# Residual, text and constant transfers of 93, 77 and 94 partitions, each made as two transfers

## What was changed

Each of the four kinds of transfer is cut along its partitions into two: 93 into 80 and 13, 77 into 64 and 13, 94 into 80 and 14. The semaphore targets follow the number of parts. Nothing else differs.

```diff
--- before.py
+++ after.py
@@ -41,6 +41,7 @@
 FH = F // 2
 FT = F // 128
 ROWS_IN = 8
+PARTS = [slice(0, N - N % 16), slice(N - N % 16, N)]
 
 
 def clear(nc, sems):
@@ -147,6 +148,7 @@
 
     GB = 8
     NG = B // GB
+    TXT = [slice(0, 64), slice(64, N - NP_TOK)]
     PER = 3
     BANKS = 7
     SQ = 4
@@ -196,14 +198,15 @@
                     load(s)
                     if s == PER + 1:
                         following.load(sp)
-                sp.dma_start(G.h[NP_TOK:N, :, 0:D], txt).then_inc(S["txt_in"], 16)
+                for part in TXT:
+                    sp.dma_start(G.h[NP_TOK:N, :, 0:D][part], txt[part]).then_inc(S["txt_in"], 16)
                 for s in range(NG):
                     sp.wait_ge(S["h_done"], s + 1)
                     sp.dma_start(h0[s * 128:(s + 1) * 128], ho[s][:]).then_inc(S["out_there"], 16)
                     sp.wait_ge(S["out_there"], 16 * (s + 1))
                     sp.dma_start(G.h[0:NP_TOK, s * GB:(s + 1) * GB, 0:D],
                                  h0[s * 128:(s + 1) * 128].rearrange("(b n) d -> n b d", n=NP_TOK)).then_inc(S["stored"], 16)
-                sp.wait_ge(S["txt_in"], 16)
+                sp.wait_ge(S["txt_in"], 16 * len(TXT))
                 sp.wait_ge(S["stored"], 16 * NG)
 
             @block.scalar
@@ -822,7 +825,8 @@
             def _(sp):
                 if layer == 0:
                     sp.wait_ge(S["gates"], 1)
-                sp.dma_start(rows.rearrange("(n b) d -> n b d", n=N), G.h).then_inc(rows_out, 16)
+                for part in PARTS:
+                    sp.dma_start(rows.rearrange("(n b) d -> n b d", n=N)[part], G.h[part]).then_inc(rows_out, 16)
                 weights.load(sp)
 
             @block.scalar
@@ -1159,7 +1163,7 @@
                                             bass.IndirectOffsetOnAxis(G.fetch_row[:, i:i + 1].bitcast(U32), 0))\
                         .then_inc(got[i % FETCH], 16)
 
-                pool.wait_ge(G.rows_out[layer], 16)
+                pool.wait_ge(G.rows_out[layer], 16 * len(PARTS))
                 for i in range(FETCH):
                     fetched(i)
                 for i in range(AHEAD):
@@ -1191,6 +1195,7 @@
     ROOT = float(ZL) ** 0.5
     S3W, S2W = CHUNKS * NK, CHUNKS * LR
     LANES = ROWS_IN
+    EDGE = [slice(0, 80), slice(80, NK)]
     with ExitStack() as ctx:
         sb, sem = allocator(nc, ctx)
         names = ("weights_in", "setup", "dve_chain", "var", "rstd", "xn", "xT_ps", "xT", "f_ps", "f", "lm", "lk",
@@ -1244,10 +1249,12 @@
                                  (wo0[:], A["wo"][0:D0]), (wo1[:], A["wo"][D0:D + 1]),
                                  (sw0[:], A["sw"][0:D0]), (sw1[:], A["sw"][D0:D + 1]),
                                  (rootw[:], A["rootw"]), (real[:], A["real"]), (side[:], A["side"]),
-                                 (dmask[:], A["dmask"]), (flat(v[0]), A["vinit"]), (flat(v[1]), A["vinit"])):
+                                 (dmask[:], A["dmask"]),
+                                 *((flat(v[i])[part], A["vinit"][part]) for i in range(2) for part in EDGE)):
                     sp.dma_start(dst, src).then_inc(S["weights_in"], 16)
                 for i, (dst, src) in enumerate(token_rows):
-                    sp.dma_start(dst, src).then_inc(rows_in[i], 16)
+                    for part in PARTS:
+                        sp.dma_start(dst[part], src[part]).then_inc(rows_in[i], 16)
 
             @block.vector
             def _(dve):
@@ -1260,7 +1267,7 @@
                     dve.memset(bank[:], 0.0)
                 dve.memset(colmax[:], 0.0)
                 dve.memset(most[:], 0.0)
-                dve.wait_ge(S["weights_in"], 16 * 14)
+                dve.wait_ge(S["weights_in"], 16 * (12 + 2 * len(EDGE)))
                 dve.tensor_scalar(wqk0[:, :, 0, :], wqk0[:, :, 0, :], 0.5 * SCALE, None, ALU.mult)
                 dve.tensor_scalar(wqk1[:, :, 0, :], wqk1[:, :, 0, :], 0.5 * SCALE, None, ALU.mult)
                 for i in range(3):
@@ -1376,7 +1383,7 @@
                         landmark_values(g - 1)
                     if 0 <= g + 7 < B:
                         if (g + 7) % (B // LANES) == 0:
-                            dve.wait_ge(rows_in[(g + 7) // (B // LANES)], 16)
+                            dve.wait_ge(rows_in[(g + 7) // (B // LANES)], 16 * len(PARTS))
                         norm_stats(dve, link, G.h[:, g + 7, 0:D], st[(g + 7) % 4], mv[(g + 7) % 4], N, S["var"])
                     if 0 <= g + 6 < B:
                         dve.wait_ge(S["rstd"], g + 7)
```

## The computation

```python
h = tok(x, gamma, beta, w, b)                        # (64, 16, 192): patches, layer norm, projection
h = jnp.concatenate([h, txt], axis=1)                # (64, 93, 192)
h = h + attention_0(layernorm(h), ...)               # 12 heads of 16, scores and weights mixed between heads
h = h + experts_0(layernorm(h), ...)                 # top-1 of 8 experts, capacity 930, width 768, gelu
h = h + attention_1(layernorm(h), ...)               # 64 landmarks, pseudo-inverse in 6 iterations
h = h + experts_1(layernorm(h), ...)                 # top-1 of 8 experts, no capacity
```

## Baseline

| what | value |
|---|---|
| time, median of 3 (lowest to highest) | 3017.8 us (3007.92 to 3022.14) |
| profiled execution, its own time | 3010.78 us |
| its span | 3008.7 us |
| busy: TensorE / VectorE / ScalarE / GpSimd | 2646.7 / 2001.7 / 1300.7 / 621.3 us |
| bytes moved, mean rate | 259.33 MB, 86 GB/s |
| `rows<-h`, two transfers | 4557.0 KB each |
| `h<-h` in the landmark stage, eight transfers | 569.6 KB each |
| `h<-txt`, one transfer | 3696.0 KB |
| `l_v<-a_vinit`, two transfers | 149.8 KB each |
| patch stage: VectorE's last result starts, takes | 119.68 us, 0.42 us |
| patch stage: the last store of new rows, and their reload, are issued | 124.01 us, 126.31 us |
| first route: VectorE's last result starts, takes | 1070.46 us, 0.21 us |
| first route: last weight transfer's issue starts, takes | 1071.52 us, 1.51 us |
| first experts: first gather starts | 1074.70 us |

### Its profile

The page is one execution under the profiler, slowest core; times in us unless marked ns, Lnnn a source line. Parts: engine busy times, 40 slices in busy tenths (PEclk is TensorE's granted clock), DMA queues, the critical chain, the costliest instruction groups (busy, mean ns, idle before and its releaser), DMA issues. The chain is left out here.

```text
span 3008.7 us, 107149 instructions
## 1 busy us (share of the span) xinstructions
PE 2646.7 (88%) x45628; PEld 2411.6 (80%) x45628; DVE 2001.7 (67%) x5037; ACT 1300.7 (43%) x3306; POOL 621.3 (21%) x1018
## 2 busy tenths in 40 slices
PE   6689999999997569973999999799999999944998
PEld 6677777777776459972999998799999999944997
DVE  7467777777774645542888888677777777742342
ACT  5345555555553024431666666333333333302443
POOL 1112222222221235530111110000000000023553
PEclk9889999999997579996999999799999999857999
DMA  7322333233332255631111111211111111025553
GB/s 231 103 53 71 76 71 71 71 71 71 73 74 53 71 187 173 174 106 73 65 67 67 67 67 67 90 56 37 52 52 41 48 52 41 7 69 180 171 175 105
DMA packets 174599, 259.33 MB, mean 86 GB/s; under 512 B 90877, under 2 KB 130666, under 8 KB 171781
## 3 DMA queue, kind: packets, MB, share of 16 engines
q1 hardware_dynamic: 163759, 232.38, 25.7%
q0 software_dynamic: 10368, 20.10, 3.1%
HBM read 174.56 MB, written 79.34 MB: 84 GB/s over the span
## 5 line engine op out<-in xcount | busy, mean ns | idle before, releaser
L1746 PE MATMUL banks<-l_w 48*48 48x64 f32 x9216 | 294.4, 224 | 15.7 <-ACT l_w L1710 14.2
L1746 PEld LDWEIGHTS banks<-l_w 48*48 48x48 f32 x9216 | 283.8, 127 | 16.7 <-ACT l_w L1710 14.4
L1746 PE MATMUL banks<-l_g 48*48 48x64 f32 (+1 forms) x9216 | 275.1, 216 | 0.0
L1746 PEld LDWEIGHTS banks<-l_g 48*48 48x48 f32 x9216 | 261.8, 123 | 7.6 <-issue 4.1
L1094 ACT ACTIVATE f_hT<-banks,f_w1s 128x128 f32<-128x128 f32 x648 | 179.4, 376 | 202.4 <-PE banks L1120 202.4
L1683 DVE SCALAR_TENSOR_TENSOR l_g<-l_w,banks 128x384 f32<-128x384 f32 x384 | 211.6, 553 | 60.6 <-PE banks L1746 25.2
L1726 ACT ACTIVATE l_c<-l_w 128x384 f32<-128x384 f32 x320 | 163.8, 523 | 180.1 <-DVE l_w L1694 133.7
L1130 PE MATMUL banks<-f_w2s,f_hT 128*128 x1296 | 239.0, 335 | 0.0
L1130 PEld LDWEIGHTS banks<-f_w2s,f_hT 128*128 128x128 f32 x1296 | 207.7, 190 | 12.8
L1694 DVE SCALAR_TENSOR_TENSOR l_w<-banks,l_c 128x384 f32<-128x384 f32 x320 | 173.0, 556 | 30.0 <-PE banks L1746 8.9
L504 DVE TENSOR_REDUCE l_nm<-banks 93x12 f32<-93x1116 f32 x64 | 84.3, 1317 | 161.9 <-PE banks L656 161.9
(11 more groups left out here) (356 smaller groups left out, 6674.3 us busy)
## 6 DMA issues: line engine op xcount, KB each, us to landing
f_w1s<-f_w SPq DMA_DIRECT2D x108, 579.0 KB, 4.1
mixed<-l_am SPq DMA_DIRECT2D x256, 104.6 KB
l_aT<-mixed SPq DMA_DIRECT2D x64, 418.5 KB
landmark_p<-l_p1T SPq DMA_DIRECT2D x64, 279.0 KB, 2.8
l_pT<-landmark_p SPq DMA_DIRECT2D x64, 279.0 KB, 2.8
landmark_w<-l_w SPq DMA_DIRECT2D x64, 195.0 KB, 3.1
l_wr<-landmark_w SPq DMA_DIRECT2D x64, 195.0 KB, 3.9
f_w2s<-f_w SPq DMA_DIRECT2D x16, 576.0 KB, 7.5
```

What stands on the lines that cost most here:

```text
L1746: last = pe.matmul(out[k, q * LM + a:(q + 1) * LM], lhs[k, q, 0:LR], rhs[k, q, a:LM], start=(q == 0 and not onto), stop=True, skip_group_c ...
```

## On the chip

The edit saved 2.6% of the run time.

The changed kernel takes 2939.36 us (median of 4, 2933.79 to 2940.49) against 3016.46 us (median of 4) for the kernel before: a ratio of 0.9743, 95% interval 0.9716 to 0.977. The difference is 77 us. The two profiled spans, 3008.7 and 2936.5 us, differ by 72.2 us.

A forecast was written before the change was run, and what follows sets the result against it. Where the change acts, one queue bounds the kernel, its transfers keeping few DMA engines busy. Second route 46, landmark 33, first route 2, patch 4 sum to 85 us; 3017.8 - 85 gives 2933 us, range 2918 to 2950 (8 in 10).

The forecast's parts named there:

- the rival that the rows' shape and not their number makes the three engines: Whole change: nothing speeds up, twelve added issues of 0.4 us make about 3023 us; no chance of its own given.
- three engines, read from a share of 0.19, and all of them after the cut: Residual transfers: 93 rows use 3 of 16 engines; 80 rows use 16 and 13 rows use 13.
- The milder miss: 13-row parts run on one engine, some 24 us for 637 KB; landmark term loses about 12 us, giving 2945 us.
- the store shrinks from 57 us to 11 to 16 us: Residual store of 4557 KB: 11 to 16 us instead of about 57, at 285 to 427 GB/s.
- what lies on the path is SyncE, blocked in its issue: Transfer waits: SyncE, blocked in its issue ahead of a barrier, is on the path; second route's last weights accepted at 2732.78 us.
- second route 46 us, first route 2 us: Routes: second gather starts near 2688, 46 us earlier; first route gains 2 us, covered by its capacity search ending at 1070.67.
- landmark stage 33 us: Landmark loads: sixteen issues take 7 us instead of eight in 41.46; VectorE starts near 1365 to 1370, 33 us less.
- patch stage 4 us earlier, as the text no longer holds up the row stores: Patch stage: last row store starts near 120.1 us instead of 124.01; next stage begins 4 us before 129.89.
- TensorE's clock costs nothing: Gaps at the waits: TensorE's clock already stands at half, so a shorter gap should cost none of it.
- twelve added issues: Whole change: twelve more transfer issues of 0.4 us each, making about 3023 us if nothing speeds up.

## Looking back

### Why the prediction was right in its time, and where it failed

The forecast was 2933 us, 85 us less; 2939.36 us and 77 us less were measured.

**The main cause.** A transfer of 93 partitions keeps three of the 16 DMA engines busy, and the cut into 80 and 13 puts all of them to work. The two waits that hang on such transfers shrink with it: the landmark stage's start by 33.6 us and the second route by 46.4 us. Shown: the store of the residual takes 84 us before, in three unbroken rows of 31 pieces, and 22.5 us after, and the DMA share while the residual comes back rises from 0.19 to 1.0. With as many transfers, but cut into 62 and 31 rows, the kernel took 3204.9 us, and the store took 152 us, in one row of 62 pieces and one of 31. These counts fit the rule that a transfer uses as many engines as the largest divisor of its row count up to 16: 3 for 93 rows, 2 and 1 for 62 and 31. With that the rival that the rows' shape and not their number makes the three engines is out, and so is the one that two transfers do better than one whatever their row counts. The Trainium skill, "DMA: Bandwidth & Descriptors", section "Why a DMA increments its semaphore by 16 and not by 1", states this rule and that the lowest-numbered engines are taken; the traces agree, with a share of 0.19 for 93 rows and of 0.10 to 0.11 for 62 and 31, and with one engine that carries pieces of both the 62 and the 31 rows. The same page, in "Rules for kernel authors", advises against two transfers of disjoint partition halves, as both spread over all 16 engines either way; here the whole of 93 rows has three engines, and the measurement decides for the split.

**Step: three engines, read from a share of 0.19, and all of them after the cut.** Right, as above. The milder miss that the prediction named, a part of 13 rows on one engine only, did not occur: the share is 1.01 to 1.03 while the parts come in.

**Step: the store shrinks from 57 us to 11 to 16 us.** The direction was right, both sizes were not: 84 and 22.5 us. I had divided the bytes by the best rate of an engine, at which a piece of 50176 bytes takes 1.86 us. Before, one of the three engines kept near it and was done with its 31 pieces after 60.6 us, but the others took 79.5 and 84.0 us; why they are slower is open. After, a piece takes 3.14 us on average, and the store moves at 207 GB/s, below the 285 GB/s that bounded the forecast. The error cost nothing here, as the route lasts longer than 22.5 us.

**Step: what lies on the path is SyncE, blocked in its issue.** This is where the mechanism was too narrow. SyncE's issue was last in the trace, but by about 9 us only: the store's last piece ended at 2723.9 us, the last weights were accepted at 2732.78 us. With the store issued from ScalarE's queue SyncE was still held 92.6 us and the kernel took 3015.27 us. With the weights issued before the store, SyncE was free after 11.5 us, the gather then waited 63.68 us for the store itself, and the kernel took 3025.74 us. The slow landing and the blocked acceptance have one cause, the three engines, and neither way of removing the block alone gained anything.

**Step: second route 46 us, first route 2 us.** Measured 46.4 and 2.3 us. These terms held although the store had been mis-sized, because after the change they end where VectorE's routing ends, and that was read from rows: in the second route VectorE ends at 2660.65 us and the first gather starts at 2662.36 us.

**Step: landmark stage 33 us.** Measured 33.6 us. With the eight loads cut alone it was 27.0 us, and the time 2990.06 us, a ratio of 0.9915 (0.9882 to 0.9947). The other 6.6 us need the constants of 94 rows cut as well: left whole, they held VectorE 10.17 us in that run, and a further 1.56 us went by until the first residual load had landed. The prediction had worked its 33 us out from SyncE's issues alone and did not ask when the constants land, so that the full term held is owed to a cut that its sum does not use.

**Step: patch stage 4 us earlier, as the text no longer holds up the row stores.** This one failed, with the wrong sign. VectorE's idle time at the hand-over rose from 9.79 to 14.90 us. With the text whole again it was 8.86 us, with 70 and 7 rows 17.06 us. I had taken it that more engines always move the text faster; it came in at 191 GB/s on all engines and at 232 GB/s with 77 rows in one transfer. Why is open. The wrong sign (4 us less forecast, 5.1 us more measured) makes 9 us of the gap between 85 us and the 72.2 us of the spans.

**What else is in the gap.** 1.8 us come up in an earlier part of the patch stage, and they go with the cut text: VectorE's last result there starts at 119.11 to 119.90 us in the five traces with the text in one transfer, and at 121.48 to 121.72 us in the three with it cut in two. SyncE is that much late already at the fourth image load (37.37 us before, 39.17 us after), well ahead of the text's own issue, and no run shows why. Another 2.7 us are the first attention. Over the eight traces of this study it took between 835.65 and 842.09 us, in no order that goes with the edits, so this is variation between executions. The landmark attention varies too, from 1239.4 to 1250.4 us from its first norm to the second route, so that the total agrees with the forecast to 8 us is in part chance.

**Step: TensorE's clock costs nothing.** Right as far as the rows show it: the granted clock is 0.50 in the shortened wait too, 1.00 by 1386 us, and outside the patch stage, the first attention, the two routes and the landmark stage's start the two traces differ by 0.5 us in sum. The prediction also counted twelve added issues; there are thirteen (one for the text, two for the stores, two for the constants, eight for the loads), which changes none of its terms.

### What to carry to other kernels

Where the DMA share stands at a small multiple of 1/16 while every engine idles, look at the partition count of the transfer in flight: cut it into a multiple of 16 and a rest, and check the rest's divisors too. Moving such a transfer to another queue or behind others does not help, as it still occupies the few engines that every other transfer needs as well. Check each transfer by itself; the text, whose 77 rows already had 11 engines by the rule above (a share of 0.76 in the trace), lost by the cut.

### What the runs showed that I had not expected

- A transfer on three engines holds up transfers on another queue: with the store on ScalarE's queue, SyncE's eight weight loads were accepted in 92.6 us, against 9.6 us when they were issued ahead of it.
- A piece of the same store slows when more engines work: 2.41 us on three, 3.14 us on 16.
- Three engines with 31 equal pieces each are not done together: after 60.6, 79.5 and 84.0 us. The slowest sets the landing.
- Text pieces of 768 bytes took 36 ns in one transfer of 77 rows and 68 to 72 ns when it was cut to use more engines, and the rate fell from 232 GB/s to 191 with 64 and 13 rows and 170 with 70 and 7.
